# Order of scores, exponential, context units and splits in the last attention of a fused perceiver kernel

### What is the reference?

```python
hidden_states = jnp.concatenate([context, latents], axis=1)
q = (latents @ Wq).reshape(b, q_len, N_KV_HEADS, N_GROUPS, HEAD_DIM)
k = (hidden_states @ Wk).reshape(b, kv_len, N_KV_HEADS, HEAD_DIM)
v = (hidden_states @ Wv).reshape(b, kv_len, N_KV_HEADS, HEAD_DIM)
scores = jnp.einsum('bqhgd,bkhd->bhgqk', q, k) * scale
attn = jax.nn.softmax(scores.astype(jnp.float32), axis=-1).astype(q.dtype)
out = jnp.einsum('bhgqk,bkhd->bqhgd', attn, v)
out = out.reshape(b, q_len, N_HEADS * HEAD_DIM)
return out @ Wo
```

### Which lines change?

TensorE computes the scores two items ahead right behind the transposes in even items too, so ahead of the unit, query or panel work. ScalarE's exponential moves up behind the context split, ahead of the query and unit copies and ahead of `panel_hi`. VectorE takes the row maximum and split ahead of the unit's lo half in every item. The context splits of batches 4 to 7 and the first four panel chunks come one item earlier.

```diff
-            **{UNITS0 + SPAN * (b - RING) - 7 + 2 * k: (CSEQ[b], k, k + 1) for b in range(RING + 1, B) for k in range(4)}}
-PANEL_AT = dict(enumerate((34, 36, 38, 40, 41, 42, 43, 43, 44, 44, 45, 45, 46, 46, 47, 47,
+            **{UNITS0 + SPAN * (b - RING) - 8 + 2 * k: (CSEQ[b], k, k + 1) for b in range(RING + 1, B) for k in range(4)}}
+PANEL_AT = dict(enumerate((33, 35, 37, 39, 41, 42, 43, 43, 44, 44, 45, 45, 46, 46, 47, 47,
                            49, 50, 50, 51, 51, 52, 52, 53, 53, 54, 55, 55, 56, 56, 57, 58)))
@@ ScalarE, item
                 if n in SPLIT_AT:
                     split_hi_of(SPLIT_AT[n][0], range(*SPLIT_AT[n][1:]))
+                if n + 2 < B * NITEM:
+                    exp_of(n + 2, r)
                 if n < LATE_Q:
                     query_half(NPANEL - 2 + n // 2, n % 2, 5)
...
                 for chunk in panel_chunks(n):
                     panel_hi(chunk)
-                if n + 2 < B * NITEM:
-                    exp_of(n + 2, r)
@@ VectorE, item
-                if n < LATE_Q and not r:
-                    query_half(NPANEL - 2 + n // 2, n % 2, 5)
-                if unit_done(n) is not None and not r:
-                    unit_of(unit_done(n), 5)
                 if more:
                     row_max(n + 2, r)
                 if n in SPLIT_AT:
                     split_lo_of(SPLIT_AT[n][0], range(*SPLIT_AT[n][1:]))
-                if n < LATE_Q and r:
+                if n < LATE_Q:
                     query_half(NPANEL - 2 + n // 2, n % 2, 5)
-                if unit_done(n) is not None and r:
+                if unit_done(n) is not None:
                     unit_of(unit_done(n), 5)
@@ TensorE, item
-                if r == 1:
-                    score_ahead(n)
+                score_ahead(n)
...
-                if r == 0:
-                    score_ahead(n)
```

### What did one profiled run look like?

The page is one execution under the profiler, slowest core; times in us unless marked ns, Lnnn a source line. Parts: engine busy times, 40 slices in busy tenths (PEclk is TensorE's granted clock), DMA queues, the critical chain, the costliest instruction groups (busy, mean ns, idle before and its releaser), DMA issues.

```text
span 621.8 us, 11461 instructions
## 1 busy us (share of the span) xinstructions
PE 566.6 (91%) x4584; PEld 354.3 (57%) x4584; DVE 402.2 (65%) x863; ACT 334.7 (54%) x719; POOL 124.4 (20%) x158
## 2 busy tenths in 40 slices
PE   4879899887798998999899998999988999969997
PEld 4438655554445787755555554555655565468643
DVE  4667886656635477766666666677788875387325
ACT  3855666635424366655555665566777864425300
POOL 1520601554440000111111111111122221300000
PEclk9989899988899999999999999999999999989999
DMA  7996020200020266112020010202232302691000
GB/s 279 387 386 217 28 69 1 70 3 1 3 67 19 69 204 190 33 50 75 1 75 1 8 67 2 75 1 80 96 103 74 96 2 97 268 332 39 0 1 34
DMA packets 28211, 55.98 MB, mean 90 GB/s; under 512 B 2080, under 2 KB 5408, under 8 KB 28032
## 3 DMA queue, kind: packets, MB, share of 16 engines
q1 hardware_dynamic: 27584, 55.26, 25.8%
q10 hardware_dynamic: 576, 0.01, 0.0%
HBM read 53.95 MB, written 0.52 MB: 88 GB/s over the span
## 4 chain that ended last, share of the span: by engine, by line
PE 63%; DVE 20%; ACT 9%; DMA 4%; issue 2%; POOL 1%; SPq 1%; POOLq 0%; DVEq 0%
PE ps L1490 16%; PE ps L1492 15%; PE ps L1491 15%; PE ps L1767 3%; PE ps L1654 3%; DVE mem L1213 3%; DVE mem L1288 3%; DMA mem<-in_ctx 2%; ACT mem L878 2%; DVE mem L1317 2%; DVE mem L1383 2%; DVE mem L1026 2%; PE ps L1872 2%; DVE mem L1036 2%; ACT mem L901 1%
## 5 line engine op out<-in xcount | busy, mean ns | idle before, releaser
L1490 PE MATMUL ps<-mem 128*128 128x512 f16 (+4 forms) x880 | 274.4, 318 | 18.5 <-DVE mem L1320 9.1
L1491 PE MATMUL ps<-mem 128*128 128x512 f16 (+4 forms) x880 | 277.0, 317 | 0.0
L1492 PE MATMUL ps<-mem 128*128 128x512 f16 (+4 forms) x880 | 269.9, 317 | 0.0
L1490 PEld LDWEIGHTS ps<-mem 128*128 128x128 f16 (+1 forms) x880 | 86.3, 98 | 88.8 <-DVE mem L1320 22.6
L1492 PEld LDWEIGHTS ps<-mem 128*128 128x128 f16 (+1 forms) x880 | 86.5, 98 | 55.8 <-issue 0.8
L1491 PEld LDWEIGHTS ps<-mem 128*128 128x128 f16 (+1 forms) x880 | 85.9, 98 | 49.6 <-issue 1.3
L616 POOL TENSOR_SCALAR mem<-mem 128x544 f32<-128x544 f32 x64 | 48.7, 761 | 277.0 <-DVE mem L1296 277.0
L878 ACT ACTIVATE mem<-ps,mem 128x544 f32<-128x544 f32 x64 | 45.7, 714 | 56.3 <-DVE mem L1291 56.1
L658 ACT ACTIVATE mem<-ps 128x512 f16<-128x512 f32 x64 | 38.1, 595 | 57.5 <-PE ps L1492 56.9
L1036 DVE SCALAR_TENSOR_TENSOR mem<-ps,mem 128x512 f16<-128x512 f32 x64 | 43.9, 686 | 38.1 <-ACT mem L658 38.1
L1317 DVE TENSOR_TENSOR mem<-ps,mem 128x512 f16<-128x512 f32 x64 | 44.2, 691 | 16.0 <-ACT mem L901 15.9
(11 more groups left out here) (175 smaller groups left out, 641.8 us busy)
## 6 DMA issues: line engine op xcount, KB each, us to landing
mem<-in_wo SPq DMA_DIRECT2D x9, 1024.0 KB, 5.4
mem<-in_ctxT SPq DMA_DIRECT2D x8, 1024.0 KB, 6.3
mem<-in_wq SPq DMA_DIRECT2D x8, 1024.0 KB, 5.3
mem<-in_ctx SPq DMA_DIRECT2D x7, 1024.0 KB, 14.9
mem<-in_ffn_gate SPq DMA_DIRECT2D x1, 2496.0 KB, 8.8
mem<-in_ffn_up SPq DMA_DIRECT2D x1, 2496.0 KB, 14.4
mem<-in_ffn_down SPq DMA_DIRECT2D x1, 2304.0 KB, 9.2
mem<-in_wq SPq DMA_DIRECT2D x1, 2048.0 KB, 16.2
```

The costliest lines, as they stand in the source:

```text
L1490: pe.matmul(dst, l_hi, r_hi, start=first, stop=False)
L1491: pe.matmul(dst, l_hi, r_lo, start=False, stop=False)
L1492: return pe.matmul(dst, l_lo, r_hi, start=False, stop=last)
```

### How long did it take before?

| what | value |
|---|---|
| time, median of 3 | 623.08 us (622.74 to 623.58) |
| profiled execution | 623.62 us, span 621.8 us |
| busy in the span: TensorE / VectorE / ScalarE / GpSimd | 566.6 / 402.2 / 334.7 / 124.4 us |
| one of L1288 (row maximum), L650 (a split on ScalarE), L1026 (on VectorE) | 721, 623, 699 ns |
| transposes of one item, first start to the next work's start, at 384.55 us | 0.59 us |
| scores of one item, same, from 385.14 us: three 128x512, three 128x32 matmuls | about 0.7 us |
| start to start of 128x512 matmuls at 383 us | 0.21 us |
| transposes (L1768), first and last | 242.7 and 519.3 us |

### What did the forecast say?

The prediction took TensorE, nearly full, to bound the attention. It summed -9 (unit stage) + 3.5 (bank 5) + 8.5 (items 49 to 58) - 1.5 (items 43 to 47) = +1.5 us on 623.1: 624.6 us, range 618 to 631.

### What happened to the run time?

New time over old: 1.0207, so slower.

The changed kernel takes 637.37 us (median of 4 runs, 635.43 to 637.71) against 623.1 us before: ratio 1.0207, 95% interval 1.0188 to 1.0225. The medians lie 14.3 us apart, while the ratio would make it 12.9 us; either is far more than the spread of the runs. Forecast were 624.6 us, 618 to 631.

What follows compares the result with a forecast made beforehand.

Steps and rivals of the forecast that it cites:

- items 49 to 58: Panel items: exponential ahead of panel halves; two-chunk items take about 4.9 us, one-chunk 4.1, against 3.6; about 8.5 us lost.
- the unit stage: Ahead of 440 us: early scores remove waits for the lo half and a context split, together 9 us gained.
- items 43 to 47: Items already late before the change, TensorE 16.73 us busy in a 20 us window: about 1.5 us gained.
- the new stall for bank 5: Behind even units, bank 5 wanted again before it is emptied: 0.2 us in some 18 even items, 3.5 us lost.

### Why was the prediction wrong?

The attention runs as 64 items of 4 heads x 32 tokens. The time of an item is taken between the starts of its first copy on ScalarE (L901) and of the next item's. Items 0 to 48 fill TensorE's gaps with query projections and context units in bank 5, the one PSUM bank that all filler work shares; items 49 to 58 are the last that make panel chunks.

**The main cause** is ScalarE's new order: the exponential two items ahead was put in front of ready work. Its input, the row maximum, comes from VectorE only 2.6 to 3 us after the item's first copy, so ScalarE stood still with copies and panel halves queued behind it. With ScalarE's order put back in every item and all the rest of the change kept, the kernel took 618.9 us instead of 637.4. The Trainium skill, page "TensorE: Matmul & The Clock Gate", section "Architectural detail: the array is 16× 32×32, not 1× 128×128", calls the queues of ScalarE and VectorE strict FIFO. The trace agrees: in one panel item of the changed kernel ScalarE was done with the item's copies at 501.66 us, had panel work queued that needed nothing more, and ran nothing until the exponential at 503.41 us.

**The wrong step: ScalarE's new order was priced in items 49 to 58 alone.** For the 49 items ahead of them the prediction put its cost at nothing. It measured 7.3 us there: items 0 to 48 took 228.8 us in the changed kernel and 221.5 us with ScalarE's order put back. With that, two of the forecast's gains were lost.

The first was the unit stage. The prediction read that the early scores would remove 9 us of waits for the lo half and a split, less 3.5 us because bank 5 is wanted sooner: 5.5 us gained ahead of the panel work. The new orders of TensorE and VectorE, with the tables, do bring about that: with ScalarE's order left as before, items 4 to 39 took 161.0 us against 166.0 before. But in the changed kernel they took 164.4 us, so 1.6 us were left of it. The prediction reckoned with full units alone. There the exponential ends about as the unit does, and most pairs of full units take 9.46 us with either order on ScalarE, against 9.31 before for those without a context split. It left out the shorter fillers. A half unit that completes in an even item is done long before the exponential; its copy was held up, and TensorE then stood 1.51 us for the bank instead of 0.25 us. Items 4 to 39 lost 3.4 us in this way, nearly all of it in the items around half units, and items 0 to 3, which hold query projections, another 0.8 us.

The second was items 43 to 47, which split two panel chunks each besides their units and were to gain 1.5 us. They lost 3.2 us: 22.8 us before, 26.0 us after. The panel halves queue behind the exponential there as they do in the panel items. The prediction's ground, TensorE busy for 16.73 of the 20 us from 460 to 480 us, does not bear on them: these items ran from 443.0 to 465.8 us, and TensorE was busy for 21.3 of those 22.8 us. Even with ScalarE's order put back they took 23.4 us, so the other moves gained nothing there, and ScalarE's order cost 2.7 us.

**The panel items: the right mechanism.** The forecast was 8.5 us lost in items 49 to 58, 4.9 us for one with two chunks and 4.1 with one. With the exponential ahead of the panel halves as the only edit to the kernel before, these ten items took 44.9 instead of 36.2 us, 8.7 more. With only that undone in the changed kernel, the whole fell from 637.4 to 627.3 us. That 8.5 came so near to 8.7 is partly luck: six of the ten items have two chunks and four have one, so the prediction's own item times give 9.8 us. Items with two chunks took 4.3 to 4.9 us, 4.7 on average, where 4.9 was said; those with one took 4.1 to 4.3, but for item 49, whose clock fell.

**A small term that was about right:** the new stall for bank 5 was put at 0.2 us behind each of some 18 even units, 3.5 us. With ScalarE's order put back TensorE waited 3.3 us for bank 5 in items 0 to 48, in 20 waits, and a pair of full units without a context split grew by 0.15 us.

**A term that was not in the sum: the granted clock.** In the profiled execution item 49, directly behind the unit stage, ran partly at half clock and took 6.05 us; the same item in the changed kernel with the panel halves ahead of the exponential again took 4.37 us. The stretch behind the items took 103.8 us instead of 102.1, at a mean granted clock of 0.97 instead of 0.98, and the one ahead of them 0.3 us less. That makes 3.0 us of the 14.1. Whether the change itself brings the slower end is open: the three profiled kernels with the exponential ahead of the panel halves took 103.3 to 103.9 us there, the three others 101.7 to 102.1, but that is one profile of each, and the mean clock of one and the same kernel also differs between executions.

**The sum.** Span after less span before, 14.1 us = -5.1 (scores, VectorE's order and tables) + 7.3 (exponential ahead of copies and panel halves, items 0 to 48) + 8.2 (ahead of panel halves, items 50 to 58) + 0.5 (bank 5 awaited in item 49) + 1.7 (that item's clock) + 0.2 (items 59 to 62) + 1.3 (rest of the span). The first term is items 0 to 62 with ScalarE's order put back (271.2 us) less before (276.4 us). Against the forecast of +1.5 us, 4.7 us were missed in items 43 to 47, 4.5 in items 0 to 42 and 48, 1.9 in items 49 to 58 (item 49's clock alone is 1.7) and 1.5 behind and ahead of them.

### What carries over to other kernels?

On an engine that works in order, an instruction that needs a late input did best here behind all work that is ready earlier, although its own result looked urgent: ask when its input arrives and what stands behind it by then. Price a move in every stage that it touches, not only in the one where its cost is plain. Check a new order on the shortest and the emptiest item, not only on the typical one. When a change bundles moves on several engines, cost each move by itself; here the new orders of TensorE and VectorE together were worth 5 us, and the new order of ScalarE cost 16 us (7.3 + 8.2 + 0.5 + 0.2).

### What did the runs show of the hardware?

The granted clock differs between executions of one and the same kernel, and the time with it. One execution of the changed kernel with the old tables took 633.62 us at a mean granted clock of 0.986 and another 641.28 us at 0.968; the kernel before, on that chip, 620.99 us at 0.989 and 625.12 us at 0.978. In the profiled execution after, the window of item 49 (columns as in the windows above) shows it, and below it the same item in the changed kernel with the panel halves ahead of the exponential again:

```profile
471.80:477.85 6.05, 5.16 (x25) 3.04 (x26) 3.41 (x9) 2.69 (x9) 1.44 (x2) 0.72 0.21 81
```

```profile
472.12:476.49 4.37, 3.48 (x25) 2.52 (x26) 3.41 (x9) 2.81 (x9) 1.13 (x2) 1.00 0.25 94
```

Same matmuls, 25 each, at a clock of 0.72 and 1.00: for part of the item TensorE ran at 1.2 instead of 2.4 GHz, and a 128x512 matmul took 0.63 us with the next starting 0.43 us behind it, then 0.38 us and 0.21 us again. Ahead of the fall TensorE had been busy 7.15 of the 10 us from 460 to 470 us and had just waited 1.45 us for bank 5. The kernel with the panel halves ahead again had been busy 7.24 of the same 10 us and had the same wait of 1.45 us, without a fall, and the changed kernel with the old tables took 4.37 us for the item too. So what decided it is not shown.
